# A graph layer on one core: x loaded first, the second group's dots in the rows' stage, mask pairs in couples

### Which function is being tuned?

```python
h0 = relu(layernorm(x))
type_sum = adj @ h0                                   # the mask sums ("conv")
gate_a = sigmoid(concat([type_sum, h0], 1) @ Wa.T + ba)
gate_b = sigmoid(concat([type_sum, h0], 1) @ Wb.T + bb)
h = h0 @ W_sa
scores = (h @ a_left)[:, None] + (h @ a_right)[None, :]
e = where(adj != 0, exp(-leaky_relu(scores, 0.01)), 0)
x_a = (e / (e.sum(1) + 1e-5)) @ h                     # the weighted sums ("attn")
x_b = adj @ (h0 @ W_gcnb) + b_gcnb
out = x + sigmoid(gate_a * x_a + gate_b * x_b)
```

### What does the change do?

The change has five parts. All four first loads of x are issued by SyncE, ahead of the masks, where ScalarE issued two of them. The remainder of the first pair of row blocks (xl16) moves from GpSimd to VectorE, and GpSimd does that of the second pair before the third batch of reciprocal deviations. Group 1's own dots run in the rows' stage on the rows in hand, as group 0's did, so that xg is loaded, normed and dotted from group 2 on (EARLY = 2). The mask sums of group 1 are moved out at step 5 (MOVED), where it was step 7, and its rows_out begins at step 7 where it was step 5 (ENDS). The conv pairs of groups 2 to 7 stand two behind one step (TOGETHER), those of group 2 from step 5 on.

```diff
--- before.py
+++ after.py
@@ -1,3 +1,4 @@
+import itertools
 import math
 from contextlib import ExitStack
 
@@ -39,22 +40,27 @@
     SPLIT = 24
     MORE = 3
     TURN = 2
+    EARLY = 2
+    TOGETHER = [2] * (PG // 2)
     assert D == 2 * P and NB == 32 and NG == 8
 
 
 
 
-    ENDS = [-2, 3, 23, 41, 58, 83, 100, 117]
+    ENDS = [-2, 5, 23, 41, 58, 83, 100, 117]
+    MOVED = [1, 5] + [b + 4 for b in ENDS[2:]]
     BEFORE = [(g, q) for q in range(PG - 2) for g in range(2)] + [(g, q) for g in range(2) for q in (PG - 2, PG - 1)]
     AFTER = [[] for _ in range(NPAIR)]
     for g in range(2, NG):
-        lo, hi = ENDS[g - 1], ENDS[g]
-        spots = [lo + 1 - (-(i + 1) * (hi - lo - 1) // PG) for i in range(PG)]
+        lo, hi = MOVED[g - 1] - 4, ENDS[g]
+
+        spots = [lo + 1 - (-q * (hi - lo - 1) // PG) for q in itertools.accumulate(TOGETHER)]
         for b in range(lo + 1, hi):
             if b % PG == PG - 1 and b not in spots:
-                spots[spots.index(b + 1)] = b
-        for q, b in enumerate(spots):
-            AFTER[b].append((g, q))
+                spots[min(i for i, c in enumerate(spots) if c > b)] = b
+        qs = iter(range(PG))
+        for b, n in zip(spots, TOGETHER):
+            AFTER[b] += [(g, q) for q in itertools.islice(qs, n)]
     CONV = BEFORE + [c for a in AFTER for c in a]
     CONV_AT = {c: k for k, c in enumerate(CONV)}
     assert len(CONV) == NPAIR and len(CONV_AT) == NPAIR
@@ -86,6 +92,7 @@
 
     RUNS = sorted([(ENDS[g] + 2, "conv", g) for g in range(NG)] + [(PG * g + PG + 1, "attn", g) for g in range(NG)])
     RUN_AT = {(kind, g): k for k, (_, kind, g) in enumerate(RUNS)}
+
 
 
     def rows_of(g):
@@ -278,7 +285,7 @@
         @block.sync
         def _(sp):
             def load_xg(g):
-                if g == 1:
+                if g == EARLY:
                     sp.wait_ge(xn_done, NB)
                 else:
                     sp.wait_ge(own_done, own_dots(g))
@@ -295,8 +302,8 @@
                 sp.wait_ge(fin_done, g + 1)
                 sp.dma_start(ob[:, rows_of(g), :, :], xres[:, :, :]).then_inc(out_done, 16)
 
-            load_x(sp, 0)
-            load_x(sp, 1)
+            for q in range(XS // 2):
+                load_x(sp, q)
             for k in range(len(BEFORE)):
                 if k == 6:
                     sp.dma_start(gate_bc[:, :, :].rearrange("p c f -> p (c f)"), gate_rows.to_broadcast((P, 2 * D))).then_inc(gate_in, 16)
@@ -314,10 +321,10 @@
                         load_adj(sp, "conv", k)
                         k += 1
                 if p == 1:
-                    load_xg(1)
+                    load_xg(EARLY)
                     load_res(0)
                 for g in range(NG - 1):
-                    if g and p == PG * g - 5:
+                    if g >= EARLY and p == PG * g - 5:
                         load_xg(g + 1)
                     if p == PG * g + 26:
                         store_out(g)
@@ -371,7 +378,7 @@
                         pool.wait_ge(xhi_done, PG)
                         pool.wait_ge(xlo_done, PG)
                         pool.wait_ge(rdot_done, NB)
-                        pool.wait_ge(own_done, own_dots(1))
+                        pool.wait_ge(own_done, own_dots(EARLY))
                         pool.wait_ge(xl16_done, PG)
                     else:
                         pool.wait_ge(merge_done, g)
@@ -393,7 +400,10 @@
 
             to_rstd(0)
             to_rstd(1)
-            for q in range(PG):
+            pool.wait_ge(xl16_done, 1)
+            rest_16(1)
+            to_rstd(2)
+            for q in range(2, PG):
                 rest_16(q)
                 if q % 2 == 0 and q // 2 + 2 < len(BATCH):
                     to_rstd(q // 2 + 2)
@@ -408,8 +418,6 @@
         def _(act):
             act.dma_start(acol[:, :], a_cols).then_inc(wst_in, 16)
             act.dma_start(wst[:, :, :].rearrange("p c f -> p (c f)"), wsat).then_inc(wst_in, 16)
-            load_x(act, 2)
-            load_x(act, 3)
             act.wait_ge(const_done, 5)
             act.activation(warm[:, :], half[:, 0:1], ACT.Exp).then_inc(warm_done, 1)
             act.wait_ge(wst_in, 32)
@@ -422,8 +430,9 @@
                     act.wait_ge(xl16_done, q - XN + 1)
                     act.wait_ge(xlo_done, q - XN + 1)
                     act.wait_ge(rdot_done, 2 * (q - XN) + 2)
-                    if q - XN in (2 * TURN, 2 * TURN + 1):
-                        act.wait_ge(own_done, 8 + 4 * (q - XN - 2 * TURN))
+                    g, t = (q - XN) // 2 - TURN, (q - XN) % 2
+                    if 0 <= g < EARLY:
+                        act.wait_ge(own_done, own_dots(g) + 2 * GB + GB * t)
                 for b in (2 * q, 2 * q + 1):
                     act.activation(xn[:, b % (2 * XN), :], xin[:, b % XS, :], ACT.Relu, bias=nmr[:, b:b + 1],
                                    scale=rstd[:, b:b + 1]).then_inc(xn_done, 1)
@@ -481,7 +490,7 @@
                     act.activation(s_hi[:, f, :].rearrange("p (k i) -> p k i", k=GB), by_block(ps[:, f, :]), ACT.Copy, scale=1.0 / XSC).then_inc(shi_done, 1)
 
             def norm_own(g, k):
-                act.wait_ge(xg_in, 16 * g)
+                act.wait_ge(xg_in, 16 * (g - EARLY + 1))
                 b = rows_of(g) * GB + k
                 act.activation(xg[:, k, :], xg[:, k, :], ACT.Relu, bias=nmr[:, b:b + 1], scale=rstd[:, b:b + 1]).then_inc(xg_done, 1)
 
@@ -543,7 +552,7 @@
                 if p == NPAIR:
                     continue
                 for g in range(NG):
-                    if p == max(ENDS[g] + 4, 1) - (g == 0):
+                    if p == MOVED[g]:
                         sum_hi("conv", g)
                     if p == PG * g + PG + 2:
                         sum_hi("attn", g)
@@ -554,7 +563,7 @@
                     if p == PG * g + PG + 9:
                         to_tanh(g)
                     if g:
-                        for k in range(GB):
+                        for k in range(GB if g >= EARLY else 0):
                             if p == PG * (g - 1) + 5 + k:
                                 norm_own(g, k)
                         if p == PG * (g - 1) + 12:
@@ -582,6 +591,10 @@
                 for b in (2 * q, 2 * q + 1):
                     dve.wait_ge(stat_done, b + 1)
                     dve.bn_aggr(mv[:, b % XS, :], stats[:, b % XS, :]).then_inc(mv_done, 1)
+
+            def rest_16_0():
+                dve.wait_ge(xh16_done, 1)
+                dve.tensor_tensor(xl16[:, 0:2, :], xn[:, 0:2, :], xh16[:, 0:2, :], ALU.subtract).then_inc(xl16_done, 1)
 
             dots = []
 
@@ -701,6 +714,7 @@
             stat(0)
             stat(1)
             stat(2)
+            rest_16_0()
             for q in range(PG):
                 if q + 3 < PG:
                     stat(q + 3)
@@ -710,17 +724,21 @@
                 rest_x(q)
                 if q == 0:
                     dve.wait_ge(wl_done, 1)
-                t = q - 2 * TURN
-                if t in (0, 1):
-                    for k in (2 * t, 2 * t + 1):
-                        dots_l(0, xn[:, (2 * (q - t) + k) % (2 * XN), :], k)
-                if t == 1:
-                    dve.wait_ge(gate_in, 16)
-                if t in (1, 2):
-                    for k in (2 * t - 2, 2 * t - 1):
-                        dots_gate(0, xn[:, (2 * (q - t) + k) % (2 * XN), :], k)
-                if t == 2:
-                    own_bias(0)
+
+                for g in range(EARLY):
+                    t = q - 2 * (TURN + g)
+                    if t in (1, 2):
+                        dve.wait_ge(gate_in, 16)
+                    if t == 2:
+                        for k in (2, 3):
+                            dots_gate(g, xn[:, (2 * (q - t) + k) % (2 * XN), :], k)
+                        own_bias(g)
+                    if t in (0, 1):
+                        for k in (2 * t, 2 * t + 1):
+                            dots_l(g, xn[:, (2 * (q - t) + k) % (2 * XN), :], k)
+                    if t == 1:
+                        for k in (0, 1):
+                            dots_gate(g, xn[:, (2 * (q - t) + k) % (2 * XN), :], k)
                 dots_r(q)
                 if q == 9:
                     dve.wait_ge(whi_done, 1)
@@ -731,8 +749,8 @@
                     to_g(2 * p)
                     to_g(2 * p + 1)
                 g, k = p // PG + 1, p % PG - 6
-                if g < NG and 0 <= k < GB:
-                    dve.wait_ge(xg_done, GB * (g - 1) + k + 1)
+                if EARLY <= g < NG and 0 <= k < GB:
+                    dve.wait_ge(xg_done, GB * (g - EARLY) + k + 1)
                     dots_l(g, xg[:, k, :], k)
                     dots_gate(g, xg[:, k, :], k)
                     if k == GB - 1:
```

### Where does the old version spend its time?

One profiled execution on the slowest core, in us unless ns is written; L12 is line 12 of the kernel. 1 busy time (PEld: TensorE's weight loads), 2 busy tenths in 40 slices (PEclk: granted clock), 3 DMA queues, 4 the chain that ended last, 5 costly groups with the idle time before them and its releaser, 6 DMA issues.

```text
span 667.3 us, 9039 instructions
## 1 busy us (share of the span) xinstructions
PE 645.6 (97%) x3016; PEld 435.7 (65%) x3016; DVE 517.0 (77%) x926; ACT 397.6 (60%) x603; POOL 378.7 (57%) x204
## 2 busy tenths in 40 slices
PE   4999979999999999999999999999999999999996
PEld 2433656667676666667667677667666676666785
DVE  5787999678786787768777699797965787666695
ACT  5566866655564646646656566564764665654663
POOL 4556455555575545635465457864576447544494
PEclk9999999999999999999999999999999999999999
DMA  8998836775587767866587455975687666776340
GB/s 321 403 395 304 321 109 221 223 232 194 188 285 253 232 189 241 301 202 216 193 291 259 162 190 185 342 241 165 212 274 277 202 203 233 254 233 200 118 157 32
DMA packets 45982, 154.36 MB, mean 231 GB/s; under 512 B 6256, under 2 KB 6896, under 8 KB 45936
## 3 DMA queue, kind: packets, MB, share of 16 engines
q1 hardware_dynamic: 23328, 82.20, 36.4%
q10 hardware_dynamic: 22608, 71.59, 31.6%
HBM read 149.56 MB, written 4.21 MB: 230 GB/s over the span
## 4 chain that ended last, share of the span: by engine, by line
PE 88%; DVE 4%; DMA 4%; issue 1%; POOL 1%; ACT 1%; DVEq 0%; ACTq 0%
PE attn_ps L806 17%; PE attn_ps L807 17%; PE attn_ps L808 17%; PE conv_ps L789 14%; PE conv_ps L790 14%; DMA xin<-in_x 3%; PE post_ps L832 2%; PE post_ps L834 2%; PE post_ps L833 2%; DVE junk L594 1%; PE post_ps L876 1%; PE attn_ps L789 1%; PE attn_ps L790 1%; DMA wst<-in_wsat 1%; DVE stats L581 1%
## 5 line engine op out<-in xcount | busy, mean ns | idle before, releaser
L381 POOL TENSOR_TENSOR esum<-esum,g_all 128x1024 f32<-128x1024 f32 x120 | 295.0, 2458 | 239.5 <-DVE g_lo L637 238.3
L637 DVE TENSOR_TENSOR g_lo<-g_all,g_hi 128x1024 fp32r<-128x1024 f32 x128 | 200.0, 1563 | 76.7 <-ACT g_hi L462 76.3
L462 ACT ACTIVATE g_hi<-g_all 128x1024 fp32r<-128x1024 f32 x128 | 135.1, 1055 | 173.1 <-PE attn_ps L808 163.4
L806 PE MATMUL attn_ps<-g_hi,x_hi 128*128 128x512 f32 x508 | 209.5, 412 | 1.9 <-DVE s_lo L645 1.5
L807 PE MATMUL attn_ps<-g_hi,x_lo 128*128 128x512 f32 x508 | 198.9, 391 | 0.0
L808 PE MATMUL attn_ps<-g_lo,x_hi 128*128 128x512 f32 x508 | 198.6, 391 | 0.0
L627 DVE SCALAR_TENSOR_TENSOR g_all<-e_ps,cap,raw 128x512 f32<-128x512 f32 x256 | 178.9, 739 | 15.6 <-ACT e_ps L455 14.7
L455 ACT ACTIVATE e_ps<-lbc,nr 128x512 f32<-128x512 f32 x256 | 166.2, 678 | 25.8 <-DVE g_all L627 17.3
L789 PE MATMUL conv_ps<-raw,xh 128*128 128x512 bf16 x424 | 165.7, 391 | 0.0
L790 PE MATMUL conv_ps<-raw,xl 128*128 128x512 bf16 x424 | 164.3, 388 | 0.0
L806 PEld LDWEIGHTS attn_ps<-g_hi,x_hi 128*128 128x128 f32 x508 | 95.7, 188 | 25.9 <-issue 1.9
(11 more groups left out here) (92 smaller groups left out, 509.9 us busy)
## 6 DMA issues: line engine op xcount, KB each, us to landing
raw<-in_adjt ACTq DMA_DIRECT2D x125, 512.0 KB, 3.4
raw<-in_adjt SPq DMA_DIRECT2D x120, 512.0 KB, 4.4
raw_more<-in_adjt SPq DMA_DIRECT2D x11, 512.0 KB, 8.7
xres<-in_x SPq DMA_DIRECT2D x8, 512.0 KB, 7.0
xin<-in_x ACTq DMA_DIRECT2D x14, 256.0 KB, 6.6
xg<-in_x SPq DMA_DIRECT2D x7, 512.0 KB, 5.9
out<-xres SPq DMA_DIRECT2D x7, 512.0 KB, 3.0
lbc<-l_scratch ACTq DMA_DIRECT2D x8, 256.0 KB, 5.6
```

The source lines that it names most:

```text
L381: pool.tensor_tensor(s, s, src, ALU.add).then_inc(esum_done, 1)
L462: act.activation(g_hi[:, p % RH, :, :], g_all[:, p % RG, :, :], ACT.Copy).then_inc(ghi_done, 1)
L637: dve.tensor_tensor(g_lo[:, p % RH, :, :], g_all[:, p % RG, :, :], g_hi[:, p % RH, :, :].bitcast(F32), ALU.subtract).then_inc(glo_done, 1)
L806: pe.matmul(attn_ps[:, f, :], x_hi[:, j, cols], hi, start=(j == 0), stop=False)
```

### What were the times without the change?

| what | value |
|---|---|
| median of 3 runs | 668.67 us |
| profiled execution, its own time | 669.23 us |
| its span in the profile | 667.3 us |
| mean granted TensorE clock | 0.993 |
| TensorE (PE) busy | 645.6 us, 97% of the span |
| VectorE (DVE) busy | 517.0 us, 77% |
| ScalarE (ACT) busy | 397.6 us, 60% |
| GpSimd (POOL) busy | 378.7 us, 57% |
| DMA | 154.36 MB, mean 231 GB/s |

### Faster or slower?

The edit saved 0.59% of the run time.

The changed kernel took 664.85 us (median of 4 runs, 664.35 to 665.55) against 668.63 us before (median of 4), a ratio of 0.9941 with a 95% interval of 0.9926 to 0.9956. The profiled execution has a span of 663.7 us, 3.6 us less than before.

A forecast was written before the change was run, and what follows sets the result against it. The prediction took TensorE as full in the long middle, with only its idle time near the start to be won: 668.7 - 4.5 (second group's way out) + 1.2 (rows' stage) = 665.4 us, range 661.0 to 669.5.

The forecast's parts named there:

- VectorE makes s_lo late because it runs group 1's dots first, and 4.5 us come off: Second group's way out: four row blocks of dots (about 6 us of VectorE) leave; 4.5 us off the end.
- perhaps 2 us: Second group's way out: VectorE's cost because s_lo now waits for the first group's last product.
- the slow clock, credited with 1 us: TensorE at 95 to 100 us, granted clock 0.80: about 1 us of the 4.5 us gain.
- s_lo two steps earlier: Second group's way out: the change puts s_lo two steps earlier, within the 4.5 us gain.
- Twelve dots cost the rows' stage about 4.5 us, half of it absorbed: VectorE's row pipeline: dots add about 4.5 us, its idle time for x absorbs about half; 1.2 us net with earlier x.
- Earlier x gives back 1 us: Rows' stage: earlier x gives back 1 us against the added dots, within the net 1.2 us added.
- Couples of mask pairs only reorder that work, so I price them at nothing: Long middle of the run, TensorE busy 100.00 of 100 us from 200 to 300 us: couples gain nothing.
- The two terms of the start: Near the start: 4.5 us off for the second group's way out, 1.2 us added for the rows' stage.

### Why was the prediction nearly right, and where it erred?

The kernel became 3.78 us faster, by the medians 668.63 to 664.85 us; 665.4 us had been forecast. Two causes carry it. Conv pairs in couples halve the number of turns between conv and other matmuls on TensorE, which saves about 1.6 us: with the couples of groups 3 to 7 undone the kernel took 666.49 us. The other is a wait of 3.5 us for the second group's s_lo (the low part of its finished mask sums, without which rows_out can't begin), which is gone. Net of the dots that this puts into the rows' stage it brings about 1.3 us: with the dots and the way out both put back the ratio to the kernel before was 0.9961, where the changed kernel has 0.9941, and the wait was back. Earlier x may add about half a microsecond, which the runs don't resolve. By the times alone these sizes are loose, since the ratios behind them have 95% intervals of 0.6 to 1.2 us to either side; the traces bear out the first two, as told below.

**VectorE makes s_lo late because it runs group 1's dots first, and 4.5 us come off: right.** Before, TensorE waited 3.5 us near 95 us for s_lo. With the dots moved and s_lo left at its old step the wait fell to 2.1 us; with both parts undone it was 3.5 us again. From the first weighted-sum matmul to step 17 (the row-sum products of group 0) four profiles of kernels with the dots moved took 77.2, 77.4, 75.6 and 75.6 us, three with the dots in the loop and the old way out 80.5, 80.7 and 81.5 us: 4.4 us between the means. The parts of the sum were less exact. Four row blocks of dots, about 6 us of VectorE, were taken out, but only two of them stood ahead of s_lo: with the dots moved and s_lo left at its old step it came 3.1 us sooner, counted from the first weighted-sum matmul. A wait of 1.8 us for g_lo (the low half of the masked exponentials that attn sums over) remained in the changed kernel, since VectorE stood 1.72 us until ScalarE had s_hi, as foreseen with "perhaps 2 us". And the slow clock, credited with 1 us, came back in that profile, 0.66 on the mean of 95 to 100 us, though not in another execution of the same loop.

**"s_lo two steps earlier" as part of that gain: nearly nothing on top.** With the way out put back alone the kernel took 665.14 us, with the dots put back alone 665.25 us, with both back 666.76 us. Either part cures most of the same wait, so their gains don't add up. In the loop the moved dots are the better cure (77.4 us to step 17 with the dots moved and the old way out, 79.6 us the other way round, one profile each), but they pay in the rows' stage; the earlier s_lo costs nothing there.

**Twelve dots cost the rows' stage about 4.5 us, half of it absorbed: right.** Over three profiles with the dots in the rows' stage and x early it ended at 74.4, 74.8 and 75.8 us, over two with the dots in the loop and x early at 72.6 and 73.2 us: about 2.1 us. TensorE's waits for xl rose from 3.9 to 6.6 us, though the first of them, 2.0 us at 15 us, shrank to 0.2 us.

**Earlier x gives back 1 us: not seen in the rows' stage, though not excluded.** With the dots in the loop the rows' stage ended at 72.6 and 73.2 us with early x, at 72.8 and 73.4 us with x as before. The start gets ahead (TensorE did 45 matmuls in 10 to 20 us where it had done 30), but the rows that come later set the end of the stage: TensorE's last wait for xl ends at 54 to 56 us in all four profiles. Putting the old order back cost 0.4 to 0.7 us, within the noise of such runs.

**"Couples of mask pairs only reorder that work, so I price them at nothing": wrong, the step that failed.** The argument took TensorE's busy 100.00 of 100 us for a proof that nothing can be won there. But matmuls overlap in the trace, each lasting 0.39 us while the next starts 0.23 us after it, so one that starts 0.01 us late leaves TensorE busy all the same. Each block of conv matmuls between attn matmuls costs TensorE about 39 ns more than the same matmuls in a row, in steps that no wait shows. With couples undone for groups 3 to 7 the kernel took 666.49 us where it took 664.85; the stretch from step 17 to the row sums of the last group took 505.83 us, with couples 504.24 us. With couples alone added to the old kernel it took 667.35 us against 668.60, and that stretch 504.34 against 505.92 us. The Trainium skill ("TensorE: Matmul & The Clock Gate", section "Back-to-back issue gap") gives two figures for 512 columns, about 216 ns as the isolated gap, by a formula in the columns alone, and about 131 ns as the sustained one, and it has no term for a turn between kinds of matmul. Here the steady steps are 226 and 227 ns, nearer the first, and the turns are extra.

The total was close in part by luck, because two errors offset each other: the missing 1.6 us of the couples, and about 1.2 us too much credit to the start. The two terms of the start were to bring 3.3 us (4.5 off for the second group's way out, 1.2 on for the rows' stage); with the couples of groups 3 to 7 undone the kernel took 666.49 us against 668.60, 2.1 us. Two profiles each, of old and of changed programs that are alike up to step 17, put most of that error into the rows' stage. It ended at 74.8 and 75.8 us where it had been 73.4 and 72.8, 2.2 us later and not 1.2; the stretch behind it, up to step 17, took 77.2 and 75.6 us in place of 80.5 and 80.7, 4.2 us less. The split is loose, since profiles of one program differ by 1.0 us in the rows' stage and by 1.6 us in the stretch behind it.

Still open: what in a turn costs the 39 ns (the type of the weights, of the moving data, or the change of accumulator) was not tried. In the trace before, a load of weights lasts 188 ns on the mean for attn and 96 ns for conv, but no run tells whether that bears on it.

### What carries over to other kernels?

A TensorE that is busy all the time can still lose time in steps a little longer than the steady one: compare a long stretch at equal work in two traces, and where two kinds of matmul alternate, try longer blocks of each. When two parts of a change aim at one wait, undo each alone and both together before crediting either. Work moved off a late engine is paid for where it lands; price that stage by the wait that ends it last.

### What did the runs show of the hardware that was not expected?

A turn between bf16 conv matmuls (float16 weights) and fp32 attn matmuls of 512 columns cost 16 ns going in and 23 ns coming out, spread over the five attn steps behind it (means over 85 and 44 turns of the trace before).

The fall of TensorE's clock behind a short wait comes in some executions only. In the changed kernel the granted clock was 0.66 on the mean of 95 to 100 us, behind a gap of 2.2 us between starts: from 94.99 to 97.97 us attn matmuls started 0.42 to 0.43 us apart, at the lower of the clock's two levels (1.2 GHz), and then 0.23 us apart again, at the upper (2.4 GHz). In the run with couples undone for groups 3 to 7, with the same program up to there and the same wait of 1.8 us, it stayed at 1.00, and in the one with the dots back too, behind a gap of 3.5 us. Windows of these two runs, in that order:

```profile
95.00:100.00 5.00, 5.00 (x23) 2.95 (x22) 5.00 (x10) 3.84 (x7) 3.78 (x2) 1.00 0.52 188
```

```profile
95.00:100.00 5.00, 5.00 (x23) 2.86 (x23) 5.00 (x14) 3.15 (x7) 2.75 (x2) 1.00 0.30 109
```

In five microseconds TensorE did 23 matmuls at full clock and 17 at 0.66, so that one fall is worth about 1.4 us (6 matmuls of 0.23 us), nearly as much as the couples. From the first attn matmul to step 17 the changed kernel and the run with couples undone, the same program there, took 77.19 and 75.61 us.
